# Row maxima of a graph-attention layer spread through a logit bank, and its logit shifts on half the partitions each

## The diff under test

The row maxima stay un-negated and before the leaky function as four bf16 columns `top`. TensorE spreads them as a row over all partitions with four 128-column matmuls, into the logit bank of the block's first unit (for block 0 into the bank of the transposes); one ScalarE activation turns that into `shift_row`. It replaces the negation and the leaky step on VectorE and the four diagonal builds. The two units of a step are shifted together, by two matmuls that contract 64 partitions each, the first on partitions 0 to 63 and the second on 64 to 127, with a lhsT of -1/64. `shifts_due` now counts steps: the shifts of step k+2 are issued ahead of the sums of step k in block 0, those of k+3 from step 8 on. The maxima made per block are 20, 16 and 12 as before; `row_max` comes after both `g_add`s of its step, and `make_shift_row` after the exponential of step 6.

```diff
+        def tops_bank(n):
+            return D if n == 0 else logit(n * CH * KT)
-        def shifts_due(v):
-            return min(UNITS, v + 6 + min(v // 8, 2))
+        def shifts_due(k):
+            return min(NB * CH, k + 3 + min(k // CH, 1))
...
-            pool.memset(onesb, 1.0).then_inc(h_ones, 1)
+            pool.memset(minus_part, -1.0 / DH).then_inc(h_ones, 1)
...
-            def make_mdiag(n):
-                act.wait_ge(neg_max_made, n + 1)
+            def make_shift_row(n):
+                act.wait_ge(tops_spread, n + 1)
                 if n >= 2:
                     act.wait_ge(g_shift, KT * (n - 1) * CH)
-                for t in range(NT):
-                    last = act.activation(mdiag[:, n % 2, t, :], ident[:, :], ACT.Copy, scale=neg_max[:, t:t + 1])
-                last.then_inc(mdiag_made, 1)
+                act.activation(shift_row[:, n % 2, :], tops_bank(n), ACT.Prelu, alpha=SLOPE).then_inc(shift_row_made, 1)
...
-                    if not last and j == MAX_AT:
-                        make_mdiag(n + 1)
                     act.wait_ge(g_added, 2 * k + 2)
                     act.activation(gprobs[k % GP], gprobs[k % GP], ACT.Exp, scale=1.0 / GS, bias=g_lift[:, 0:1]).then_inc(g_exped, 1)
+                    if not last and j == MAX_AT:
+                        make_shift_row(n + 1)
...
-                dve.scalar_tensor_tensor(neg, G, -1.0, s1, ALU.mult, ALU.subtract).then_inc(max_step, 1)
-                dve.wait_ge(max_step, n * MAXSTEPS + 2)
-                if n > 0:
-                    dve.wait_ge(mdiag_made, n)
-                dve.scalar_tensor_tensor(neg_max[:, :], neg, SLOPE, neg, ALU.mult, ALU.min).then_inc(neg_max_made, 1)
-            def make_first_diagonals():
-                ...
+                dve.wait_ge(max_step, 2 * n + 1)
+                dve.tensor_tensor(top[:, :], G, s12[:, bass.ts(n, NT), 0], ALU.add).then_inc(max_step, 1)
...
-            def shift(u):
-                n, j = divmod(u // KT, CH)
-                if u % (KT * CH) == 0:
-                    pe.wait_ge(mdiag_made, n + 1)
-                pe.wait_ge(g_leaky, max(u + 1, LOGITS))
-                pe.matmul(logit(u), lhsT=onesb, rhs=mdiag[:, n % 2, :, :].rearrange("p t c -> p (t c)"),
-                          start=False, stop=True, skip_group_check=True).then_inc(g_shift, 1)
+            def spread_tops(n):
+                pe.wait_ge(max_step, 2 * n + 2)
+                for t in range(NT):
+                    last = pe.matmul(tops_bank(n)[:, t * P:(t + 1) * P], lhsT=top[:, t:t + 1].to_broadcast([P, P]), rhs=identb[:, :],
+                                     start=t == 0, stop=t == NT - 1, skip_group_check=True)
+                last.then_inc(tops_spread, 1)
+            def shift(k):
+                n, j = divmod(k, CH)
+                if j == 0:
+                    pe.wait_ge(shift_row_made, n + 1)
+                pe.wait_ge(g_leaky, max(KT * (k + 1), LOGITS))
+                for i in range(KT):
+                    part = slice(i * DH, (i + 1) * DH)
+                    pe.matmul(logit(KT * k + i), lhsT=minus_part[part, :], rhs=shift_row[part, n % 2, :],
+                              start=False, stop=True, skip_group_check=True).then_inc(g_shift, 1)
...
-            shifted = LOGITS
+            shifted = 1
             for v in range(2 * (NB * CH - 2)):
-                while shifted < shifts_due(v):
-                    n, j = divmod(shifted // KT, CH)
-                    if n < NB - 1 and j == MAX_AT and shifted % KT == 1:
-                        run_transpose(n + 1)
-                    shift(shifted)
-                    shifted += 1
+                k, h = divmod(v, 2)
+                if h == 0:
+                    while shifted < shifts_due(k):
+                        shift(shifted)
+                        shifted += 1
+                        n, j = divmod(shifted, CH)
+                        if 0 < n < NB and j == 0:
+                            spread_tops(n)
+                elif shifted // CH < NB - 1 and shifted % CH == MAX_AT + 1:
+                    run_transpose(shifted // CH + 1)
```

More of the change, by code:

```diff
@@ L115, in adj_resnorm_kernel @@
         shared = sb("shared", [P, NT, P], F32)
-        mdiag = sb("mdiag", [P, 2, NT, P], BF16)
+        shift_row = sb("shift_row", [P, 2, BLK], BF16)
         bo_hi, bo_lo = (shared[:, 2 * i:2 * i + 2, :].rearrange("p t c -> p (t c)").bitcast(F16)[:, 0:F] for i in range(2))
@@ L124, in adj_resnorm_kernel @@
         bo_rows = rows[:, 0, 0:F // 2].bitcast(F16)
-        ones16 = mdiag[:, 1, 0, :].bitcast(F16)
+        ones16 = shift_row[:, 1, 0:P].bitcast(F16)
         s12 = sb("s12", [P, MT, 2], F32)
@@ L133, in adj_resnorm_kernel @@
         g_lift = sb("g_lift", [P, 1], F32)
-        msm = sb("msm", [P, 2, NT], F32)
-        neg_max = sb("neg_max", [P, NT], F32)
+        top = sb("top", [P, NT], BF16)
         nmr = sb("nmr", [P, NT], F32)
@@ L153, in adj_resnorm_kernel @@
         run = kf[:, 6 * BLK:7 * BLK]
-        onesb = kf[:, 7 * BLK:7 * BLK + P // 2].bitcast(BF16)
+        minus_part = kf[:, 7 * BLK:7 * BLK + P // 2].bitcast(BF16)
         pbf = probs[:, :, :, :].rearrange("p s i c -> p (s i c)").bitcast(BF16).rearrange(
@@ L222, in adj_resnorm_kernel @@
         run_step, run_T, max_step = sem("run_step"), sem("run_T"), sem("max_step")
-        neg_max_made, mdiag_made = sem("neg_max_made"), sem("mdiag_made")
+        tops_spread, shift_row_made = sem("tops_spread"), sem("shift_row_made")
         s1_psum, s1row_made = sem("s1_psum"), sem("s1row_made")
@@ L237, in adj_resnorm_kernel @@
         block = ctx.enter_context(nc.Block())
-        MAXSTEPS = 2
         MAX_AT = 6
@@ L458, in _ @@
                 pool.sem_inc(s, AHEAD)
-            pool.memset(mdiag[:, 0, :, :], 0.0).then_inc(zeros_made, 1)
+            pool.memset(shift_row[:, 0, :], 0.0).then_inc(zeros_made, 1)
             pool.memset(ident[:, :], 0.0).then_inc(const_made, 1)
@@ L794, in leaky @@
                     act.wait_ge(s1row_made, n + 1)
+                    if n > 0:
+                        act.wait_ge(shift_row_made, n + 1)
                 if u < LOGITS:
@@ L879, in _ @@
                 leaky(u)
+            make_shift_row(0)
             for n in range(1, NB):
@@ L1139, in run_max @@
                 if n > 0 and m == 0:
-                    dve.wait_ge(max_step, (n - 1) * MAXSTEPS + 1)
+                    if n == 1:
+                        dve.wait_ge(shift_row_made, 1)
+                    else:
+                        dve.wait_ge(max_step, 2 * n)
                 if m == 0:
@@ L1149, in row_max @@
             def row_max(n):
-                G, neg = (msm[:, i, :] for i in range(2))
-                s1 = s12[:, bass.ts(n, NT), 0]
+                G = D[:, 0:NT]
                 dve.wait_ge(run_T, n + 1 + AHEAD)
                 dve.tensor_reduce(G, D.rearrange("p (t c) -> p t c", t=NT), AX.X, ALU.max).then_inc(max_step, 1)
-                dve.wait_ge(max_step, n * MAXSTEPS + 1)
-                dve.scalar_tensor_tensor(neg, G, -1.0, s1, ALU.mult, ALU.subtract).then_inc(max_step, 1)
-                dve.wait_ge(max_step, n * MAXSTEPS + 2)
-                if n > 0:
-                    dve.wait_ge(mdiag_made, n)
-                dve.scalar_tensor_tensor(neg_max[:, :], neg, SLOPE, neg, ALU.mult, ALU.min).then_inc(neg_max_made, 1)
-            def make_first_diagonals():
[L1165 to L1168, removed]
+                dve.wait_ge(max_step, 2 * n + 1)
+                dve.tensor_tensor(top[:, :], G, s12[:, bass.ts(n, NT), 0], ALU.add).then_inc(max_step, 1)
             def g_acc(q):
@@ L1260, in gat @@
                     g_add(k, 0)
-                    if n + 1 < NB and j == MAX_AT:
-                        row_max(n + 1)
-                    else:
+                    if j != MAX_AT:
                         for block, m in RUN_AT[k][:1]:
@@ L1266, in gat @@
                     g_add(k, 1)
+                    if n + 1 < NB and j == MAX_AT:
+                        row_max(n + 1)
                     for block, m in RUN_AT[k][0 if j == MAX_AT else 1:]:
@@ L1337, in _ @@
             row_max(0)
-            make_first_diagonals()
             for n in range(NB):
@@ L1666, in warm_up @@
                 pe.wait_ge(zeros_made, 1)
-                zeros = mdiag[:, 0, :, :].rearrange("p t c -> p (t c)")
+                zeros = shift_row[:, 0, :]
                 for i in range(WARM):
@@ L1732, in _ @@
             pe.wait_ge(h_ones, 2)
-            for u in range(LOGITS):
-                shift(u)
+            spread_tops(0)
+            shift(0)
             spread(2)
@@ L1737, in _ @@
             pe.wait_ge(h_read, MT + AHEAD)
-            shifted = LOGITS
+            shifted = 1
             for v in range(2 * (NB * CH - 2)):
-                while shifted < shifts_due(v):
-                    n, j = divmod(shifted // KT, CH)
-                    if n < NB - 1 and j == MAX_AT and shifted % KT == 1:
```

(9 more changed lines are left out.)

## What the kernel has to compute

```python
h = jnp.einsum('bnf,fo->bno', x, W)
s1 = jnp.einsum('bno,o->bn', h, a[:F, 0])
s2 = jnp.einsum('bno,o->bn', h, a[F:, 0])
e = jax.nn.leaky_relu(s1[:, :, None] + s2[:, None, :], negative_slope=0.2)
e = e + (1.0 - adj) * -1000000000.0
attention = jax.nn.softmax(e, axis=-1)
out = jnp.einsum('bnm,bmo->bno', attention, h)
x = layernorm(x + out)
```

## Baseline

| what | value |
|---|---|
| time, median of 3 | 475.23 us |
| the profiled execution | 474.67 us, span 472.9 us (cores 469.9 to 472.9) |
| PE busy | 436.6 us, 92% |
| DVE busy | 400.4 us, 85% |
| ACT busy | 314.2 us, 66% |
| POOL busy | 348.8 us, 74% |
| shift matmuls (L1566) | 64, busy 23.8 us, mean 383 ns |
| first shift of layer 1, last sum | about 356.2 us, about 464.9 us |

### Its profile

How to read it: one execution, slowest core, us unless ns; L and a number is a source line. 1 busy time by engine, 2 the same in 40 slices (tenths; PEclk the granted TensorE clock), 3 DMA queues, 4 the chain that set the end, 5 groups by cost and what they waited for, 6 DMA issues and landing times.

```text
span 472.9 us, 12554 instructions; the slowest of 8 cores (469.9 to 472.9 us)
## 1 busy us (share of the span) xinstructions
PE 436.6 (92%) x5339; PEld 320.8 (68%) x5339; DVE 400.4 (85%) x691; ACT 314.2 (66%) x390; POOL 348.8 (74%) x293
## 2 busy tenths in 40 slices
PE   5998999999999989999988998988986999999995
PEld 2554777677776856776766786757853877787884
DVE  1455889999998989898999899999988899988744
ACT  2326768886755958766958664755677687878680
POOL 1334778899898799889899789888673566655793
PEclk9899999999999999999999999999998999999998
DMA  7897600643001020411310101000010000000013
GB/s 169 170 151 135 91 2 1 117 65 47 1 2 47 1 46 3 92 24 46 44 26 3 46 3 46 1 1 26 23 46 2 0 1 1 2 0 1 1 46 134
DMA packets 17271, 19.67 MB, mean 42 GB/s; under 512 B 1344, under 2 KB 15680, under 8 KB 17216
## 3 DMA queue, kind: packets, MB, share of 16 engines
q0 software_dynamic: 7488, 8.39, 12.1%
q1 hardware_dynamic: 9184, 9.97, 7.5%
q10 hardware_dynamic: 544, 0.52, 0.4%
HBM read 23.07 MB, written 2.10 MB: 53 GB/s over the span
## 4 chain that ended last, share of the span: by engine, by line
PE 56%; DVE 22%; POOL 8%; ACT 7%; issue 5%; DMA 1%; POOLq 0%; SPq 0%; DVEq 0%
PE S L1430 9%; PE R L1461 9%; DVE probs L957 9%; PE S L1382 6%; POOL prest L541 5%; PE S L1579 5%; PE S L1578 5%; PE S L1580 5%; PE R L1382 5%; PE R L1457 3%; ACT probs L709 3%; PE R L1566 3%; PE R L1458 2%; PE R L1459 2%; DVE R L986 2%
## 5 line engine op out<-in xcount | busy, mean ns | idle before, releaser
L541 POOL TENSOR_TENSOR prest<-probs 128x1024 f16<-128x1024 f32 x96 | 182.7, 1917 | 40.3 <-ACT probs L709 40.0
L709 ACT ACTIVATE probs<-probs,lift 128x1024 f32<-128x1024 f32 x128 | 145.5, 1148 | 80.0 <-DVE probs L957 79.7
L957 DVE SCALAR_TENSOR_TENSOR probs<-S,limit 128x1024 f32<-128x1024 f32 x128 | 151.2, 1213 | 2.1 <-PE S L1430 1.9
L1430 PE MATMUL S<-Q,K 64*128 64x512 f16 x768 | 96.4, 378 | 10.0 <-DVE probs L957 8.8
L1457 PE MATMUL R<-V,probs 128*128 128x65 f16 x768 | 100.7, 194 | 3.7 <-DVE osb L984 1.6
L1457 PEld LDWEIGHTS R<-V,probs 128*128 128x128 bf16 x768 | 83.6, 113 | 29.6 <-issue 18.5
L1458 PE MATMUL R<-V,probs 128*128 128x64 f16 x768 | 100.6, 194 | 0.0
L1459 PE MATMUL R<-V,prest 128*128 128x65 f16 x768 | 99.4, 192 | 0.0
L1461 PE MATMUL R<-V,probs 128*128 128x65 f32 x512 | 89.7, 288 | 0.0
L1461 PEld LDWEIGHTS R<-V,probs 128*128 128x128 f32 x512 | 76.7, 190 | 0.0
L1459 PEld LDWEIGHTS R<-V,prest 128*128 128x128 f16 x768 | 72.4, 99 | 0.0
(11 more groups left out here) (207 smaller groups left out, 803.2 us busy)
## 6 DMA issues: line engine op xcount, KB each, us to landing
limit<-adj POOLq DMA_DIRECT2D x12, 512.0 KB, 11.3
xin<-x SPq DMA_DIRECT2D x4, 512.0 KB, 3.9
Q<-x1t SPq DMA_DIRECT2D x4, 512.0 KB, 2.9
probs<-x SPq DMA_DIRECT2D x2, 512.0 KB, 11.9
Q<-adj POOLq DMA_DIRECT2D x4, 256.0 KB, 4.0
out<-xTh SPq DMA_DIRECT2D x2, 512.0 KB, 3.2
xin<-x SPq DMA_DIRECT2D x2, 256.0 KB, 5.9
x1t<-x SPq DMA_DIRECT2D x1, 512.0 KB, 10.3
```

Source lines behind the costliest of these rows:

```text
L541: pool.tensor_tensor(prest[:, t % SLOTS, :, :], probs[:, t % SLOTS, :, :], pbf[:, t % SLOTS, :, :], ALU.subtract).then_inc(pool_rest_made, 1)
L709: act.activation(probs[:, t % SLOTS, :, :], probs[:, t % SLOTS, :, :], ACT.Exp, scale=1.0 / SC, bias=lift[:, 0:1]).then_inc(exped, 1)
L957: dve.scalar_tensor_tensor(probs[:, t % SLOTS, :, :], S[:, t % 2, :, :], -CLIP, limit[:, tile(t), blk(n)].unsqueeze(1).to_broadcast([P, 2, ...
L1430: last = pe.matmul(S[:, t % 2, e, :], lhsT=K[rows_e, kk, o, m * P:(m + 1) * P], rhs=Q[rows_e, n, qk * FT + o, :], start=(kk, qk) == passes ...
```

## Expected

TensorE was taken to bound layer 1 almost throughout, with VectorE a close second through the first blocks. Gains of 2.0 + 1.2 + 0.6 + 0.5 less 0.6 gave 3.7 us, so 471.5 us, range 469.2 to 474.6.

## Timing with the edit

Run time stayed within half a per cent, up by 0.38%.

The changed kernel takes 476.88 us (median of 23 runs) against 475.23 us of the kernel before (23 runs): 1.0038 times as long, 95% interval 1.0029 to 1.0046. The forecast was 471.5 us. The profiled execution took 476.60 us, its span 474.8 us (cores 470.6 to 474.8), where before had 474.67 and 472.9 us. Two of the 23 runs of the changed kernel (533.7 and 515.9 us) had a lower granted clock on one die throughout, and the ratio leaves them out. The last sum of the kernel before starts at 467.4 us on core 5, not at about 464.9.

The account below looks back on a forecast made before the run.

Parts of the forecast that it names:

- TensorE bounds the layer, VectorE comes close behind: Layer 1: TensorE busy almost throughout, 24.00 of 24 us late; VectorE a close second limit through the first blocks.
- A pair of half-partition shifts costs 0.23 us in place of 0.43, so 0.20 us a step: Each step's two shifts on TensorE: halves run side by side, 6 us over some 30 steps if TensorE alone decided.
- The terms of 2.0, 1.2 and 0.6 us: Gains from paired shifts: 2.0 us in the last third, 1.2 in the middle, 0.6 in the first 40 us.
- The shorter handover gets back half of 4.6 us of waits, less what the start and step 8 pay: 0.5 us net: Handover of the maxima: one activation for four and one VectorE operation less shorten six waits behind the leaky activations.
- The four spreading matmuls cost 0.6 us in all: Four matmuls a block spreading the maxima on TensorE: a cost of about 0.6 us in all, subtracted from the gains.
- The strongest way to the other side: Blocks 0 and 1: later first units make TensorE wait for GpSimd, about 477 us; slower by over 0.2%: chance 0.13.

## Afterwards

### Why the prediction was wrong

The main cause, outright: the change took nothing off TensorE, which bounds the layer, because a pair of half-partition shifts saves no time where it stands alone between full-partition sums; and the new places of the shifts gathered the waits of three block starts into one gap at the start of block 1, after which TensorE's clock fell to its lower level in four of the eight cores. The step stayed at 3.08 us. With the shifts in pairs but on all partitions the kernel took 476.87 us, the changed kernel 476.88 us. With the lead raised two steps earlier, away from the block's start, it took 475.21 us, and with the gap merely filled by useless matmuls 475.62 us. The slowest core of the profiled execution is none of the four; it ran its first 24 sums at the lower clock, which stays open below.

The steps of the prediction, one by one:

- **TensorE bounds the layer, VectorE comes close behind.** The first half held: TensorE is busy 24.00 of 24 us late in both kernels. VectorE's closeness never mattered, as TensorE got no faster.
- **A pair of half-partition shifts costs 0.23 us in place of 0.43, so 0.20 us a step.** This is the step that failed. Layer 0 starts 12 half-partition matmuls in 1.40 us, and dividing by six pairs spread a fixed cost over six: that of the passage, from full-partition matmuls to half-partition ones and back. In the changed kernel each passage serves one pair: 0.42 us. With every pair issued twice the step grew from 3.08 to 3.30 us, so the pair itself is 0.22 and the passage 0.2 us. The Trainium skill, "TensorE: Matmul & The Clock Gate", Part 3, on what overlaps, says that a weight load runs beside matmuls in flight only where its row group is another one. The trace agrees at the passage, where the pair's load and that of the first sum behind it come 0.21 and 0.23 us late. It does not agree among the sums: their loads and matmuls all take the same 128 rows, and a load still comes one matmul early, so there the measurement decides. The terms of 2.0, 1.2 and 0.6 us that hung on this step are all nought.
- **The shorter handover gets back half of 4.6 us of waits, less what the start and step 8 pay: 0.5 us net.** The mechanism was right and the size wrong, twice. Only 1.9 of the 4.6 us lay at block starts; the rest stood ahead of the first sum and was no smaller there (2.8 us before, 3.1 after, in core 1; the first sum came 0.1 us later, counted from the transposes of block 0's maxima). With the spread alone and the shifts at their old places the 1.9 us did fall by half, to 0.95. And step 8 pays more than was counted: 1.58 us for the second pair behind the leaky activations, then 0.83 us for accumulators that VectorE frees only after the masks of step 10. So recorded waits in the sums went from 1.9 to 2.4 us: a loss of 0.5 us where a gain of 0.5 was forecast, though start to start, with two delays before that no wait records, they fell by 0.3 (below). With the second pair moved between the two halves of the sums, a single wait for the accumulators of 2.80 us took the place of both, and the kernel took 479.50 us; the pair that was left there stood too late by itself.
- **The four spreading matmuls cost 0.6 us in all.** They take 0.23 us a block, 0.7 us over three blocks: right.
- **What the prediction did not have: the clock.** In four cores 16 or 17 sums behind step 8 took 0.21 in place of 0.11 us, some 1.7 us in such a core (16 times 0.105). With five useless matmuls in the gap no core had them, and cores with equally many slow sums at the start went through the sums 1.7 us faster. The Trainium skill, "TensorE: Matmul & The Clock Gate", Part 1, puts the clock down to how busy TensorE has lately been; the filled gap agrees: from its first pair to the first sum behind it took 3.19 us as without the filling, TensorE was busier in it, and the slow sums went.
- **The strongest way to the other side was GpSimd's latency in block 0, 477 us.** The time was close to this, the reason was another: TensorE never waited for GpSimd, and the steps of block 0 kept 3.08 us.

On core 1, from first to last sum, the sum reads: 102.9 us before, plus 1.7 for the lower clock, plus 0.7 for the spreads, less 0.3 for the waits is 105.0; measured were 104.5. The waits are counted here from start to start, beyond the usual distance: 2.8 us before, with 0.28 and 0.18 us ahead of two shifts for which no wait is recorded, and 2.5 after. The 0.5 us left over are small differences around transposes, shifts and first sums that I don't assign.

What stays open: the length of the first stretch at the lower clock. It covered 11 to 14 sums in seven cores before, but 21 to 24 in two or three cores of the changed kernel, of the one with the spread alone, of the one with the lead raised earlier and of the one with the gap filled, and in none of the one with full shifts in pairs. It costs such a core 1.3 us or a little more (12 to 13 times 0.105) and was not tried by itself; it may be why no variant came out faster than the kernel before. With the lead raised at step 6, six cores took 102.0 to 102.4 us from first to last sum, where seven of the eight before took 102.9 to 103.5, and the two with 24 slow sums took 103.4 and 103.5. Over its ten runs the mean core took 471.2 us against 471.6 before, the slowest core 473.2 against 473.0. So placed, the change does shorten most cores, but not the slowest.

### What to carry to other kernels

Price a half-partition matmul with its passage: read the fixed cost from a run of them by its ends, not by its mean, and expect a gain only where several pairs follow each other. When waits are moved, add up where they land: here three waits of 0.4 to 1.0 us apart cost their length, but 2.4 us in one place cost the clock as well, in four cores of eight. And when an issue point moves, ask which later work in the other engine's program order (here freeing the accumulators) hangs behind it.

### What the runs showed of the hardware that was not expected

- A passage between 128-partition and 64-partition matmuls and back costs 0.2 us, whether one pair stands between or two (0.42 and 0.64 us beyond a step of plain sums).
- TensorE busy for 0.78 of 3.1 us was followed by the lower clock in four cores of eight (with full shifts in pairs and 1.22 us busy of 3.2, in all eight; with each pair issued twice and 1.01 us busy of 3.2, in two; with one wait of 2.80 us, in six). With 1.1 us more of matmuls in the same gap (2.07 us busy of 3.2) or with one wait of 1.6 us alone, it was followed by it in none.
- Weight loads of 128 rows started one matmul early, beside a matmul in flight on the same 128 rows, while loads at the change from 128 to 64 rows and back came 0.21 and 0.23 us late.
